# Three blocks in a row, eight batches: the idle products of batch 0 and of the last feed-forward removed

### Which function is being tuned?

```python
x = x + retention(_layernorm(x))   # sigmoid(x Wr) * cumulated (k*v) with decay, rmsnorm, Wo; ternary weights
x = x + ffn(_layernorm(x))
x = x + attention(_layernorm(x))   # 16 heads of 8, causal, ALiBi bias
x = x + ffn(_layernorm(x))         # the same weights as the first

def ffn(x):
    xr = mu_r * x + (1 - mu_r) * x_prev      # x_prev: x of the token before
    xk = mu_k * x + (1 - mu_k) * x_prev
    return sigmoid(xr @ W_r.T) * (square(relu(xk @ W_k.T)) @ W_v.T)
```

### Which lines change?

Every count in `KEEP_BUSY` becomes 0, so that no idle product is issued; the waits and the order of all other instructions stay.

```diff
 KEEP_BUSY = {
-    "start": 34,
-    "turn weights": 1,
-    "retention k 0": 5,
-    "sum squares 0": 8,
-    "retention out 0": 1,
-    "turn ffn1 0": 17,
-    "ffn r ffn1 0": 5,
-    "ffn v ffn1 0": 8,
-    "turn attention 0": 15,
-    "attention q 0": 2,
-    "first pass 0": 40,
-    "turn heads 7": 1,
-    "turn ffn2 7": 20,
-    "ffn r ffn2 7": 6,
+    "start": 0,
+    "turn weights": 0,
+    "retention k 0": 0,
+    "sum squares 0": 0,
+    "retention out 0": 0,
+    "turn ffn1 0": 0,
+    "ffn r ffn1 0": 0,
+    "ffn v ffn1 0": 0,
+    "turn attention 0": 0,
+    "attention q 0": 0,
+    "first pass 0": 0,
+    "turn heads 7": 0,
+    "turn ffn2 7": 0,
+    "ffn r ffn2 7": 0,
 }
```

### What does the profiler show before the change?

The page is one execution under the profiler, slowest core; times in us unless marked ns, Lnnn a source line. Parts: engine busy times, 40 slices in busy tenths (PEclk is TensorE's granted clock), DMA queues, the critical chain, the costliest instruction groups (busy, mean ns, idle before and its releaser), DMA issues. The chain is left out here.

```text
span 545.7 us, 10037 instructions
## 1 busy us (share of the span) xinstructions
PE 479.7 (88%) x3644; PEld 295.8 (54%) x3644; DVE 370.0 (68%) x902; ACT 291.1 (53%) x542; POOL 324.4 (59%) x415
## 2 busy tenths in 40 slices
PE   8877779789898989799987989798979999999884
PEld 8756475445455645455554646464545555555453
DVE  7425136858679776779497858777677858788422
ACT  4111403356665666466744764466646675776731
POOL 3153773364968486847767585848684666323631
PEclk9879797889999999999999999899999999999998
DMA  8930251530116111510233021401150025000000
GB/s 183 144 55 1 61 162 29 153 102 2 29 31 166 31 30 50 159 38 2 78 90 106 2 69 50 136 2 28 52 146 31 2 80 168 8 22 2 2 21 19
DMA packets 30457, 34.67 MB, mean 64 GB/s; under 512 B 5892, under 2 KB 26756, under 8 KB 30212
## 3 DMA queue, kind: packets, MB, share of 16 engines
q1 hardware_dynamic: 29688, 33.51, 23.9%
q10 hardware_dynamic: 720, 0.53, 0.4%
HBM read 19.07 MB, written 14.68 MB: 62 GB/s over the span
## 5 line engine op out<-in xcount | busy, mean ns | idle before, releaser
L745 ACT ACTIVATE pt<-s_bank 128x512 f32<-128x512 f32 (+1 forms) x352 | 188.5, 559 | 113.8 <-PE s_bank L1200 113.2
L611 POOL TENSOR_SCALAR_AFFINE_SELECT pt<-pt 128x512 f32<-128x512 f32 x128 | 86.2, 683 | 119.8 <-ACT pt L745 119.8
L1200 PE MATMUL s_bank<-q_aug,k_aug 98*128 98x256 bf16 (+3 forms) x512 | 128.4, 304 | 5.9 <-DMA q_aug<-m_rows 4.7
L1170 PE MATMUL s_bank<-k_aug,q_aug 96*128 96x384 bf16 (+3 forms) x512 | 124.6, 305 | 5.7 <-DVE bmax L944 3.4
L944 DVE TENSOR_REDUCE bmax<-s_bank 128x4 f32<-128x512 f32 x128 | 83.4, 683 | 42.6 <-PE s_bank L1180 42.6
L938 DVE TENSOR_REDUCE negm<-s_bank 128x1 f32<-128x512 f32 x128 | 85.2, 683 | 31.8 <-PE s_bank L1180 31.5
L1216 PE MATMUL o_bank<-pt,v_aug 128*32 128x512 f32 (+3 forms) x1024 | 91.8, 454 | 0.0
L1170 PEld LDWEIGHTS s_bank<-k_aug,q_aug 96*128 96x128 bf16 x512 | 45.4, 99 | 69.7 <-issue 33.1
L1180 PE MATMUL s_bank<-mask_b,id_b 128*128 128x256 bf16 (+1 forms) x320 | 81.8, 256 | 0.0
L1200 PEld LDWEIGHTS s_bank<-q_aug,k_aug 98*128 98x128 bf16 x512 | 45.8, 99 | 41.0 <-ACT pt L745 6.5
L940 DVE TENSOR_REDUCE negm<-s_bank 128x2 f32<-128x512 f32 x64 | 41.3, 680 | 7.0 <-PE s_bank L1180 7.0
(11 more groups left out here) (165 smaller groups left out, 728.7 us busy)
## 6 DMA issues: line engine op xcount, KB each, us to landing
q_dram<-qparts SPq DMA_DIRECT2D x48, 128.0 KB, 2.4
k_dram<-kparts SPq DMA_DIRECT2D x48, 128.0 KB, 2.4
q_aug<-q_dram SPq DMA_DIRECT2D x32, 192.0 KB, 3.2
k_aug<-k_dram SPq DMA_DIRECT2D x32, 192.0 KB, 3.6
x_in<-x SPq DMA_DIRECT2D x8, 256.0 KB, 4.7
out<-dx_ffn SPq DMA_DIRECT2D x8, 256.0 KB, 2.5
q_aug<-aug_q SPq DMA_DIRECT2D x2, 768.0 KB
k_aug<-aug_k SPq DMA_DIRECT2D x2, 768.0 KB
```

What stands on the lines that cost most here:

```text
L611: pool.affine_select(out=blk, in_=blk, compare_op=ALU.is_ge, fill=0.0, base=0, pattern=[[0, G], [1, P]], channel_multiplier=-1).then_inc(m ...
L745: act.activation(pt[s % 2][:, a:a + n], s2_bank[(g + i) % 2][:, 0:n], ACT.Exp).then_inc(exp_done, 1)
L1170: pe.matmul(bank[:, col:col + n], q_aug[p][0:MROW, head, q * P:(q + 1) * P], k_aug[p][0:MROW, head, 0:n], start=(col == 0), stop=False)
L1200: last = pe.matmul(s2_bank[(g + i) % 2][:, c * w:(c + 1) * w], k_aug[p][0:KROWS, G * g + h, j * P:(j + 1) * P], q_aug[p][0:KROWS, G * g + ...
```

### How fast was the old version?

| | us |
|---|---|
| median of 3 runs | 543.4 (542.59 to 545.75) |
| profiled execution, its own time | 547.48 |
| its span | 545.7 |
| TensorE products (PE) busy | 479.7 (88%) |
| VectorE (DVE) busy | 370.0 (68%) |
| GpSimd (POOL) busy | 324.4 (59%) |
| ScalarE (ACT) busy | 291.1 (53%) |
| mean granted TensorE clock | 0.959 of full speed |
| idle products (L1072), first and last start | 1.1 to 77.7 and 525.1 to 534.8 |

### What happened to the run time?

The edit cost 2.3% of the run time.

The kernel without idle products takes 557.1 us (median of 4 runs, 553.83 to 557.78) against 543.53 us: ratio 1.0232, 95% interval 1.018 to 1.0284. That is 12.6 us (9.8 to 15.4) by the ratio, 13.6 us by the medians. It is slower, as forecast, but by more than twice the 5.5 us forecast, and outside the range.

What follows compares the result with a forecast made beforehand. Serial chains of small steps were taken to bound batch 0 and the last feed-forward, TensorE the stretch between. 543.4 us plus 2.5 (start) plus 3 (end) gave 548.9 us, range 544.5 to 553.5.

Steps and rivals of the forecast that it cites:

- The price of the start: Batch 0, without its opening idle products: the first retention runs cold, put at +2.5 us net.
- The giving back: Batch 0: real products no longer held up by idle ones, about 2 us at ffn1 and 0.4 us at retention's output.
- The middle: Between batch 0 and the last feed-forward: bound by TensorE, order unchanged, passes the delay on whole, adding nothing.
- The end: Last feed-forward: gap near 5 us, then the last four groups of real products at half speed, +3 us.
- The 40 products ahead of the first pass: Batch 0, before the first pass: they end when its operands land, delay nothing, and the clock falls right behind them anyway.
- The rival by which the change would have been faster: Start's real products keep the clock up, held-up ones come 2.4 us sooner, end costs 1 us: 542 us; chance of faster 0.05.

### Why the prediction had the direction right and the size wrong

**Main cause.** Without idle products TensorE enters the serial chain of batch 0 at half its clock, and the first retention costs most. With only the 49 idle products of that retention gone (34 of them ahead of everything else) the kernel takes 548.6 us against 542.69 us, ratio 1.0111 (1.0082 to 1.014). That is 6.0 us of the 12.6 us of the whole change. One projection of it then takes 2.05 us instead of 1.10 us, its row sums 1.83 instead of 1.05 us, and all of them stand in one chain. In the trace without any idle products its output product starts 3.0 us later, at 25.45 instead of 22.43 us. How 3 us there become 6.0 us at the end is told below, and is shown in part only. The Trainium skill, TensorE: Matmul & The Clock Gate, in Part 1 on the clock gate, says that the throttled state is the default and that activity releases it. The durations at 9 to 20 us bear this out for a TensorE that had done nothing before.

**The price of the start was mis-sized; this is the step that failed.** The forecast put the start at 2.5 us: about 3.5 to 4.5 us lost, 2.4 us given back, because idle products stood in the way of real ones (its own terms add up to 1.1 to 2.1 us, and it rounded up). By the times batch 0 is worth 7.8 us: with its 136 products gone alone the kernel takes 551.59 us, ratio 1.0144 (1.0091 to 1.0197). The loss was there. The giving back was there too, but it did not last. These are four steps of TensorE, first in the kernel before, then in the kernel with all idle products gone:

```profile
38.37 1.76 PE L1081 MATMUL a_bank<-wf,xr_ffn 128*128 128x128 f32 x8
39.97 1.02 PE L1076 MATMUL c_bank<-xnt_retention,wa 128*128 128x512 f32 x2
...
47.60 1.16 PE L1081 MATMUL c_bank<-wa,kvw 128*128 128x128 f32 x8 [0.25 <-DVE msq L897]
...
56.36 1.57 PE L1076 MATMUL c_bank<-xnt_attention,wb 128*128 128x512 f32 x2 [0.24 <-ACT xnt_attention L672]
```

```profile
39.73 1.92 PE L1081 MATMUL a_bank<-wf,xr_ffn 128*128 128x128 f32 x8
41.44 1.89 PE L1076 MATMUL c_bank<-xnt_retention,wa 128*128 128x512 f32 x2
...
49.95 2.05 PE L1081 MATMUL c_bank<-wa,kvw 128*128 128x128 f32 x8 [0.26 <-DVE msq L897]
...
60.06 2.08 PE L1076 MATMUL c_bank<-xnt_attention,wb 128*128 128x512 f32 x2 [0.69 <-ACT xnt_attention L672]
```

The projection ahead of them starts 3.5 us late (37.87 against 34.37 us), the first feed-forward's product only 1.4 us: 2.1 us are given back. Then batch 1's retention, which runs between batch 0's small steps, is cold too. Its second projection takes 1.89 us instead of 1.02 us, and its output product starts 2.4 us late and takes 2.05 us instead of 1.16 us. VectorE takes that product ahead of batch 0's statistics for attention; it starts on it at 52.05 us instead of 48.80 us, after a wait of 2.15 us for TensorE. Attention's turn (1.11 us instead of 0.66 us) adds the rest, and attention's q product starts 3.7 us late. The forecast put all of these at nothing. With only the 47 idle products of the first feed-forward and attention gone it was the same: the feed-forward product came 1.0 us sooner, attention's q product 1.1 us later, and that kernel took 544.14 us, ratio 1.002 (0.9982 to 1.0059).

In the trace with none at all, GpSimd begins to split batch 0's q at 65.82 us against 61.6 us, the mean of three traces that keep the early idle products. In the trace of before it began at 62.13 us. So the delay that enters attention is 3.7 to 4.2 us, not 2.5. The rest of the 7.8 us is made behind that point.

**The middle did not pass the delay on unchanged; this step failed too.** The forecast took it that the long middle, bound by TensorE, adds nothing. Take two traces that lie near their kernels' medians: the one without the 40 products ahead of the first pass (542.92 us) and the one without the first retention's 49 (547.92 us). The second is 3.3 us later at the split of q, 2.2 us at the second of ScalarE's 32 copies of `o_bank`, and 5.0 us at the last. In the trace with all idle products gone the middle adds too: from the second to the last copy it needs 398.7 us, against 395.8 us on average in the three traces with the early idle products. The four traces without the first retention's average 398.1 us.

Two events make up most of this, together 2.8 us in the trace without the first retention's products and in the one without any. One is a late load of row maxima near 488 us, worth 1.3 us. This is the longest wait of TensorE from 470 to 510 us of the kernel with all idle products gone (total, times, longest):

```profile
PE s_bank L1200 <- DMA q_aug<-m_rows: 1.2, 1, 1.2
```

The load was late by 0.5 to 1.3 us in all five traces that lack early idle products, by 0.2 us in one of the three that keep them, and not at all in the other two. The second is a stretch at half clock between 509 and 518 us, worth 1.5 us between the third last and second last copy. Timeline of TensorE in the same kernel:

```profile
512.34 0.66 PE L1066 MATMUL c_bank<-id_f,xn_ffn 128*128 128x128 f32 x4 [1.62 <-POOL xn_ffn L412]
...
514.93 1.94 PE L1216 MATMUL o_bank<-pt,v_aug 128*32 128x512 f32 x8
```

The same product took 1.06 us in the kernel before. Three of the five traces that lack early idle products have this stretch, and none of the three that keep them. Why a late start should bring such events, or whether it does, no run isolates. With eight traces it may in part be chance, and this stays open.

**The end was about right.** The forecast was 3 us, from the last four groups of products at half clock. From the last copy of `o_bank` to the end the change adds 3.2 us in the trace. With only the 27 idle products at the end gone the kernel takes 545.23 us, ratio 1.0041 (1.0007 to 1.0075), or 2.2 us (0.4 to 4.1); there the very last product had its full clock back and took 1.16 us.

**The 40 products ahead of the first pass were judged rightly, as far as they were tried alone.** The forecast said that they delay nothing and buy nothing. With them alone gone the kernel takes 543.48 us, ratio 0.9997 (0.9968 to 1.0026). With the 96 earlier ones of batch 0 gone as well, the kernel took 549.21 us with the 40 and 551.59 us without them. The intervals of the two overlap, so whether the 40 are worth something there stays open.

**The trace read was not a typical execution.** The profiled execution of before took 547.48 us, 4 us over the median, with a mean clock of 0.959. Of 25 timed runs of the same kernel, three were like it, at 547.35 to 548.53 us and a clock of 0.961 or 0.962; the other 22 took 539.24 to 544.53 us at 0.966 to 0.977. So some stretches at half clock that the forecast took as there anyway are likely absent in most executions. One such difference is seen: from 54 to 60 us the kernel before had a clock of 0.74 (first line), and the kernel that differs from it only at the end had 1.00 in the same stretch (second line), by their windows:

```profile
54.00:60.00 6.00, 3.60 (x15) 2.13 (x16) 0.96 (x4) 0.60 (x1) 4.24 (x6) 0.74 0.00 0
```

```profile
54.00:60.00 6.00, 3.54 (x16) 2.09 (x17) 0.57 (x3) 1.22 (x3) 3.92 (x5) 1.00 0.00 0
```

Against such an execution the idle products are worth more than the one trace of before lets one read. That trace reached the last copy at 523.97 us, the three with the early idle products at 521.4 us on average. Added up by traces: 8.4 us at the last copy of `o_bank` (529.85 less 521.4) and 3.2 us behind it make 11.6 us, inside the 9.8 to 15.4 us of the times.

The rival by which the change would have been faster, at 542 us, held that the real products keep the clock up by themselves. In the trace with none it was at 0.50 from 30 to 40 us and from 50 to 60 us, which speaks against it, though from 40 to 50 us the real products did bring it to 0.84 on average.

### What carries over to other kernels?

Idle products were worth most here where TensorE would enter a serial chain of real ones cold, above all at the very beginning, where it can do nothing else anyway. The 40 ahead of a stage whose next work waits for a load and for GpSimd bought nothing that shows. Price a half clock on the whole chain up to its next true slack, with the products of other batches that stand in it. Before building a sum on a trace, compare its own time and mean clock with those of the timed runs: here the trace was 4 us slow, at the very thing that the change acts on.

### What did the runs show of the hardware?

The clock column can read 1.00 while TensorE runs at half speed. Without idle products the windows give 1.00 for the first 20 us, yet the first turn takes 1.09 us (0.60 us before) and a projection 2.05 us (1.10 us before). The column falls only after 20 us, to 0.64 for 20 to 30 us. For the first stretch durations decide, not the clock column.

The same gap does not always go with a fall of the clock. Behind a gap of 2.90 us at 55 us it fell in the trace of the kernel before; behind one of 2.89 us at the same product of the kernel changed only at the end it stayed at 1.00. Behind one of 1.62 us at 512 us it fell in the trace with all idle products gone, and behind one of 1.63 us at the same product of the kernel before it did not. The Trainium skill, TensorE: Matmul & The Clock Gate, in Part 1, says that the point at which the clock rises varies from run to run. The traces agree: the 34 opening products, the same in each kernel that has them, took 10.01, 9.92, 9.46 and 10.76 us in four traces, and the last two projections of the first retention, where nothing runs ahead of it, took 3.22, 3.62, 2.72 and 2.50 us in the other four.
